# A transformer block's weight preparation: in a stage of its own, or spread over the end of the attention and the start of the feed-forward

## The diff under test

The two code blocks become one, and every buffer gets an address by hand, so that the feed-forward part's buffers lie where attention buffers have become free. The loads of its weights wait for single attention events (the last projection, the last product with the values, the last output product) instead of the block's end. The quantisation of the first weight is cut into pieces that VectorE does in the attention's last eight steps. Two folds, the transposes of the quantised weight and the first batch's quantisation are done in the two steps that drain the attention; the other folds and splits go into iterations 0 and 1 of the feed-forward pipeline, each waited for where it is first used. There is no `setup_done`. The arithmetic is the same.

```diff
+        wq_raw = at("wq_raw", 19.5, [P, KC, REP * P])        # attention
+        raw = at("raw", 19.5, [P, KC, HID])                  # feed-forward, same place
...
@@ SyncE
-            sp.wait_ge(z.acc_done, STEPS)
+            sp.wait_ge(z.wq_lo, NG)
+            sp.wait_ge(z.wq_hi, NG)
+            sp.dma_start(raw[:, :, :], io["w0"]).then_inc(f.w0_in, 16)
+            sp.wait_ge(z.kv_proj, STEPS)
+            sp.dma_start(w2_raw[:, :, :], io["w2"]).then_inc(f.fold_in, 16)
+            sp.dma_start(cwt_raw[:, :, :], io["cwt"]).then_inc(f.fold_in, 16)
+            sp.dma_start(wa_raw[:, :, :], io["wa"]).then_inc(f.wa_in, 16)
...
+            sp.wait_ge(z.pv_tile, STEPS * NT)
+            sp.dma_start(we_raw[:, 0:KC, :], io["we0"]).then_inc(f.we_in, 16)
...
+            sp.wait_ge(z.wo_done, STEPS)
+            sp.dma_start(four_raw[:, :, :], io["fourier"]).then_inc(f.four_in, 16)
...
+            sp.wait_ge(f.pe_fold, KC)
+            sp.dma_start(wb_raw[:, :, :], io["wb"]).then_inc(f.wb_in, 16)
...
@@ VectorE
+            def w0_piece(n, place):
+                c = (n.k - (STEPS - 8)) // 2
+                if 0 <= c < KC:
+                    if n.k % 2 == 0:
+                        (w0_first, w0_scale, w0_exponent)[place](c)
+                    else:
+                        (w0_round, w0_back, w0_clamp)[place](c)
...
             def step(n, before, prev, cur, nxt):
...
+                    w0_piece(n, 0)
                     top(n, 0)
...
+                if n.k == STEPS:
+                    q_scale(0)
...
+                w0_piece(n, 1)
+                if n.k == STEPS:
+                    wc_lo(0)
+                    q_round(0)
...
+                w0_piece(n, 2)
...
             run(dve, step)
+            wa_lo()
+            wc_lo(1)
+            a_lin0(0)
+            q_scale(1)
...
@@ TensorE
                     turn_probs(n0, 1, cur)
+                    if n.k == STEPS:
+                        fold(0)
                     values(n0, 0)
...
+                if n.k == STEPS + 1:
+                    a_quantised(0)
+                    fold(1)
...
+                if n.k == STEPS:
+                    turn_w0()
                 if prev:
                     turn_probs(n0, 4, cur)
                     values(n0, 3)
+                if n.k == STEPS:
+                    router_weight()
...
             run(pe, step)
-            pe.wait_ge(z.setup_done, 1)
-            a_quantised(0)
             a_lin0(0)
-            for s in range(NB + 3):
+            fold(2)
+            a_x1(0)
+            fold(3)
+            a_w1(0)
+            turn_lora()
+            a_y(0)
+            fold_lora()
+            a_wr(0)
+            a_wa(0)
+            fold_bias()
+            a_quantised(1)
+            a_lin0(1)
+            for s in range(1, NB + 3):
...
+                if s == 1:
+                    fold_fourier()
                 if a < NB:
                     a_x1(a)
...
+                if s == 1:
+                    fold_encoder()
                 if a < NB:
                     a_w1(a)
...
+                if s == 1:
+                    fold_third()
```

More of the change, by code:

```diff
@@ new lines, with part, program, semaphore @@
+WEIGHTS = ("wc0", "wr", "wa", "wc1", "wc2", "wc3", "wx", "la", "lb", "wb", "we0", "we1", "ag", "l3b")
+def part(name):
+    return WEIGHTS.index(name) + 1
+KB = 1024
+FIRST = 16512
+def program(nc, io):
+    with ExitStack() as ctx:
+        def semaphore(name):
+            return ctx.enter_context(nc.semaphore(name))
+        def at(name, offset, shape, dt=F32):
+            return nc.alloc_sbuf_tensor_at(name, shape, dt, offset=FIRST + int(offset * KB))
+        small_at = [int(16.75 * KB)]
+        def small(name, shape, dt=F32):
+            place = small_at[0]
+            size = int(np.prod(shape[1:])) * 4
+            small_at[0] += (size + 31) // 32 * 32
+            assert small_at[0] <= 19.5 * KB
+            return nc.alloc_sbuf_tensor_at(name, shape, dt, offset=FIRST + place)
@@ L196, in attention @@
[L196 to L204, removed]
+        acc = at("acc", 0, [P, NB, HID])
+        ident = at("ident", 16, [P, P])
+        identb = at("identb", 16.5, [P, P], BF16)
@@ new lines, in program @@
+        nbias = small("nbias", [P, 2, REP])
+        lsum = small("lsum", [P, 2, REP])
+        rsum = small("rsum", [P, 2, REP])
+        len_i = small("len_i", [P, NB], I32)
+        len_f = small("len_f", [P, NB])
+        pos_f = small("pos_f", [P, NB])
+        cols = small("cols", [P, 3])
+        table = small("table", [P, NB * CT], I32)
+        table_f = small("table_f", [P, NB * CT])
+        rows = small("rows", [P, NB, CT], I32)
+        one_i = small("one_i", [P, CT], I32)
+        half_pi = small("half_pi", [P, 1])
@@ new lines, in _ @@
+            sp.dma_start(wb_raw[:, :, :], io["wb"]).then_inc(f.wb_in, 16)
+            sp.wait_ge(f.pe_fold, KC + 2)
+            sp.dma_start(l3a_raw[:, :, :], io["l3a"]).then_inc(f.l3a_in, 16)
+            load_residual(3)
+            sp.wait_ge(f.pe_four, 3)
+            sp.dma_start(bias3[:, :], io["bias3"].rearrange("(a b) -> a b", a=1).to_broadcast([P, HID])).then_inc(f.bias3_in, 16)
+            sp.dma_start(l3b_raw[:, :, :], io["l3b"]).then_inc(f.l3b_in, 16)
+            for s in range(2, NB + 3):
+                if s >= 3:
+                    sp.wait_ge(f.out_sb, s - 2)
+                    sp.dma_start(io["out"][s - 3], osb[:, :]).then_inc(f.out_sent, 16)
+                if s + 2 < NB:
+                    load_residual(s + 2)
@@ L339, in _ @@
             run(pool, step)
+            gather_w1(0)
+            gather_lora()
+            split_w1(0)
+            for s in range(NB + 3):
+                a, b, d = s, s - 1, s - 3
+                if a + 1 < NB:
+                    gather_w1(a + 1)
+                if 0 <= d < NB:
+                    bias_3(d)
+                if a + 1 < NB:
+                    split_w1(a + 1)
+                if 0 <= b < NB:
+                    bias_2(b)
         @block.scalar
@@ new lines, in lb_hi, with wb_hi, we_hi @@
+            def lb_hi():
+                act.wait_ge(f.pe_fold, KC + 1)
+                act.activation(lbc[:, 0, :], up, ACT.Copy, scale=2.0)
+                act.activation(lbx[:, 0, :], up_t[:, 0:NX], ACT.Copy, scale=2.0).then_inc(f.high, 1)
+            def wb_hi():
+                act.wait_ge(f.wb_in, 16)
+                act.wait_ge(f.pe_fold, KC + 2)
+                hi(wb[:, 0, :, :], wb_raw[:, :, :], f.high)
+            def we_hi(half):
+                act.wait_ge(f.we_in, 32)
+                hi(we[:, 0, half * KC:(half + 1) * KC, :], we_raw[:, half * KC:(half + 1) * KC, :], f.high)
@@ L456, in _ @@
             run(act, step)
+            a_quantised(0)
+            wc_hi(1)
+            wc_hi(2)
+            a_x1(0)
+            wc_hi(3)
+            wx_hi()
+            a_y(0)
+            lora_hi()
+            a_y_turned(0)
+            lb_hi()
+            b_exp(0)
+            w1_hi(1)
+            a_quantised(1)
+            wb_hi()
+            for s in range(1, NB + 3):
+                a, b, c, d = s, s - 1, s - 2, s - 3
+                if 0 <= d < NB:
+                    d_lora(d)
+                if a < NB:
+                    a_x1(a)
+                if s == 2:
+                    l3b_hi()
+                if 0 <= b < NB:
+                    b_gated(b)
+                if s == 1:
+                    four_copy()
+                if a < NB:
+                    a_y(a)
+                if 0 <= c < NB:
+                    c_mix(c)
+                if a + 1 < NB:
+                    w1_hi(a + 1)
+                if s == 1:
+                    we_hi(0)
+                if a < NB:
+                    a_y_turned(a)
+                if 0 <= b < NB:
+                    b_x2(b)
+                if s == 1:
+                    we_hi(1)
+                if a < NB:
+                    b_exp(a)
+                if 0 <= b < NB:
+                    b_lora(b)
+                if s == 1:
+                    ag_hi()
+                if a + 1 < NB:
+                    a_quantised(a + 1)
+                if 0 <= c < NB:
+                    d_x3(c)
+                if 0 <= b < NB:
+                    c_exp(b)
         @block.vector
@@ new lines, in folded_biases, with wb_lo, we_lo @@
+            def folded_biases():
+                dve.wait_ge(f.pe_fold, KC + 2)
+                dve.wait_ge(f.bias2_in, 16)
+                dve.tensor_tensor(bias2[:, :], mix0, bias2[:, :], ALU.add)
+                dve.tensor_copy(biasx[:, :], mix1[:, 0:NX]).then_inc(f.bias_sb, 1)
+            def wb_lo():
+                dve.wait_ge(f.high, part("wb"))
+                lo(wb[:, 1, :, :], wb_raw[:, :, :], wb[:, 0, :, :], f.low)
+            def we_lo(half):
+                dve.wait_ge(f.high, part(f"we{half}"))
+                lo(we[:, 1, half * KC:(half + 1) * KC, :], we_raw[:, half * KC:(half + 1) * KC, :],
+                   we[:, 0, half * KC:(half + 1) * KC, :], f.low)
```

(244 more changed lines are left out.)

1343 lines of the change are left out of this document (553 added, 790 removed).

## The computation

```python
x = x + mx_linear(attention(x), L0_weight, L0_bias)      # input and weight quantised to fp8 in blocks of 32
x = x + experts64(x @ L1_weight[adapter].T)              # low-rank experts, top 16 of 64, gated
x = x + lowrank16(x @ W.T + b + lora(x))                 # base_w(y) + base_b, top 2 of 16, gated
x = x + fourier(x @ B_sel.T @ A_sel.T)                   # W_base(y) + b_base + fourier update
# x: 8 batches of 128 tokens x 512; attention: 32 query heads in 8 groups of 4, 512 cached keys + 128 new
```

## The kernel as it stood

| | |
|---|---|
| time, median of 3 (lowest, highest) | 1649.19 us (1647.52, 1649.69) |
| profiled execution: its time, its span | 1649.09 us, 1647.3 us |
| mean granted TensorE clock, share of full | 0.939 |
| TensorE busy, 8130 matmuls | 1458.0 us, 89% |
| VectorE busy | 1190.0 us, 72% |
| ScalarE busy | 946.1 us, 57% |
| GpSimd busy | 621.1 us, 38% |

### Its profile

One profiled execution on the slowest core, in us unless ns is written; L12 is line 12 of the kernel. 1 busy time (PEld: TensorE's weight loads), 2 busy tenths in 40 slices (PEclk: granted clock), 3 DMA queues, 4 the chain that ended last, 5 costly groups with the idle time before them and its releaser, 6 DMA issues. The chain is left out here.

```text
span 1647.3 us, 24108 instructions
## 1 busy us (share of the span) xinstructions
PE 1458.0 (89%) x8130; PEld 1230.3 (75%) x8130; DVE 1190.0 (72%) x2783; ACT 946.1 (57%) x2290; POOL 621.1 (38%) x596
## 2 busy tenths in 40 slices
PE   4899999999999999999999999999982465999996
PEld 3688888878888878887888878788872233788875
DVE  7877877777777778777787777787765416677752
ACT  5677766767766777677677667676750211223211
POOL 5435443554444454435544444544300002323200
PEclk9999999999999999999999999999986686899997
DMA  4301110111111011101110110010001322011100
GB/s 138 115 27 65 35 55 27 65 41 44 33 65 52 27 65 39 52 26 65 55 33 30 65 52 29 25 39 26 26 1 66 141 83 102 30 61 52 39 14 14
DMA packets 25500, 83.08 MB, mean 50 GB/s; under 512 B 7185, under 2 KB 8081, under 8 KB 21153
## 3 DMA queue, kind: packets, MB, share of 16 engines
q0 software_dynamic: 13600, 42.48, 8.2%
q1 hardware_dynamic: 11152, 38.90, 6.8%
q10 hardware_dynamic: 624, 0.15, 0.0%
HBM read 79.41 MB, written 2.10 MB: 49 GB/s over the span
## 5 line engine op out<-in xcount | busy, mean ns | idle before, releaser
L547 DVE CUSTOM_DVE_ANT_0 prob<-S,mask,rms 128x640 f32<-128x640 f32 x256 | 225.6, 881 | 159.4 <-PE S L660 159.2
L286 POOL DMA_INDIRECT kv_raw<-in_kv,rows x256 | 277.6, 1085 | 126.3 <-issue 62.5
L660 PE MATMUL S<-kT,qT 128*128 128x320 f32 x1536 | 285.3, 323 | 29.3 <-DVE kT L576 28.0
L660 PEld LDWEIGHTS S<-kT,qT 128*128 128x128 f32 x1536 | 244.8, 195 | 64.0 <-issue 50.8
L370 ACT ACTIVATE pT<-T 128x512 fp32r<-128x512 f32 x320 | 188.7, 590 | 168.6 <-PE T L682 168.5
L695 PE MATMUL O<-pT,vc 128*128 128x512 f32 x768 | 245.7, 429 | 20.2 <-DVE pT L537 20.1
L537 DVE TENSOR_TENSOR pT<-T,pT 128x512 fp32r<-128x512 f32 x320 | 220.5, 689 | 41.6 <-ACT pT L370 40.1
L300 POOL TENSOR_TENSOR vc<-kv_raw,vc 128x512 fp32r<-128x512 f32 x64 | 84.3, 1317 | 430.8 <-ACT vc L399 430.8
L711 PE MATMUL M<-wq,xT 128*128 128x512 f32 x768 | 210.9, 423 | 18.4 <-DVE wq L477 13.4
L375 ACT ACTIVATE prob<-prob,nbias 128x640 f32<-128x640 f32 x256 | 211.7, 827 | 17.5 <-DVE nbias L547 11.1
L682 PE MATMUL T<-ident,prob 128*128 128x128 f32 x1280 | 197.7, 278 | 2.1 <-DVE prob L561 2.1
(11 more groups left out here) (296 smaller groups left out, 2320.4 us busy)
## 6 DMA issues: line engine op xcount, KB each, us to landing
wq_raw<-in_wq SPq DMA_DIRECT2D x8, 1024.0 KB, 4.7
wo_raw<-in_wo SPq DMA_DIRECT2D x8, 1024.0 KB, 4.8
wkv_raw<-in_wkv SPq DMA_DIRECT2D x8, 512.0 KB, 3.3
kv_raw<-in_kv,rows POOLq DMA_INDIRECT x256, 3.1
raw<-in_w SPq DMA_DIRECT2D x3, 1024.0 KB, 5.2
res<-in_x SPq DMA_DIRECT2D x8, 256.0 KB, 2.9
out_x<-osb SPq DMA_DIRECT2D x8, 256.0 KB, 2.8
wo_raw<-in_xT SPq DMA_DIRECT2D x4, 256.0 KB, 7.2
```

The costliest lines, as they stand in the source:

```text
L286: pool.indirect_dma_start(kv_raw[:, n.par, t, :], None, io["kv"], bass.IndirectOffsetOnAxis(ap=rows[:, n.c, t:t + 1], axis=0))\
L547: dve.tensor_tensor_reduce(prob[:, n.par, h, :].rearrange("p (a k) -> p a k", a=2), S[:, h % 2, :, 0:HALF], mask[:, n.c, :].rearrange("p ( ...
L660: ins = pe.matmul(S[:, h % 2, half, 0:HALF], qT[:, a, h * P:(h + 1) * P], kT[:, b, half * HALF:(half + 1) * HALF], start=(a == 0 and b == ...
```

## On the chip

| | before | after |
|---|---|---|
| time, median (lowest, highest) | 1648.88 us (1647.52, 1649.69), 4 runs | 1557.79 us (1555.35, 1560.05), 4 runs |
| profiled execution: its time, its span | 1649.09 us, 1647.3 us | 1555.35 us, 1553.6 us |

The account below looks back on a forecast made before the run. Where the change acts, a serial chain, not an engine, was taken to bound the kernel. 1649 - 116 + 12 + 6 + 9 + 11 = 1571 us, less 4 for the clock: 1567 us, range 1545 to 1592.

Parts of the forecast that it names:

- Almost all of the 116 us leaves the path.: Between the feed-forward part's first load and the first batch's first product: almost all 116 us of serial preparation goes.
- Quantising in the last eight attention steps costs 12 us.: Last eight attention steps: VectorE's pieces, about 24 us, stand ahead of operations TensorE awaits, 1.5 us a step: 12 us.
- Folds and transposes in the drain cost 6 us.: Draining attention: two folds and some transposes, 13 us, go where TensorE is idle 2.64 us in 20: plus 6 us.
- Folds in iteration 0 cost 9 us, in iteration 1 11 us.: Iteration 0: four folds, 17 us, add 9; iteration 1: third block's folds, about 9 us, and late splits add 11.
- A higher clock is worth 4 us.: Transition to the feed-forward part: a TensorE that hardly pauses keeps a higher clock, taking off some 4 us.
- The way to a slower kernel: Loads find places free no earlier than the attention's end, preparation stays serial: about 1670 us; chance of slower 0.02.

## Looking back

### Why the prediction was right, and which of its sizes were off

Forecast were 1567 us, between 1545 and 1592; measured 1557.79 us, 91 us less than before instead of 82.

The main cause of the outcome is that the serial preparation between attention and feed-forward part, 121.06 us from the attention's last accumulation to the first batch's first eviction, shrank to 3.49 us, while its work cost only 25 us elsewhere. Undone step by step, the change gives back its gain in three parts. With the late folds and splits in one piece ahead of the first batch the kernel took 1577.6 us, so interleaving them with the first batches is worth 20 us. With the quantisation, the first folds and the loads also behind the attention it took 1606.4 us: starting loads and work beside the attention's last steps is worth 29 us. With the loads made to wait for the work ahead of them it took 1655.7 us, no less than the 1650.4 of the kernel before: that transfers do not wait for buffers or for earlier work is worth most of the remaining 44 us. These waits were longer than the old ones (46.8 us of transfers in the chain of waits against 32.5), so up to some 9 us of the 44, as an estimate, may belong to the single block itself.

- **"Almost all of the 116 us leaves the path."** Right: from the last accumulation to the first eviction 117.6 of 121.06 us left it. But the prediction took them as one block. Some 32 us of them were transfers standing in line. With all preparation still behind the attention, but the loads issued together, 8.4 us of transfers were left, so most of that part needs no overlap with the attention at all.
- **Quantising in the last eight attention steps costs 12 us.** This size was off: 6.8 us. With the pieces taken out of the steps and done in one go in the drain, the steps ran at their old pace (187.75 us for ten, 187.89 before) and the drain grew by 19.8 us. VectorE's idle time took up most of the 24 us, its busy share rising from 30.95 of 40 to 18.48 of 20 us; a 1.5 us delay per step was too much.
- **Folds and transposes in the drain cost 6 us.** Measured 7.8.
- **Folds in iteration 0 cost 9 us, in iteration 1 11 us.** Measured 5.3 and 5.4 us, off by 3.7 and 5.6. TensorE took the folds of iteration 0 at 31.03 us busy of 33, at granted clock 1.00, where before the iteration ran at 0.71 with TensorE busy for 14.76 of 24.5 us. With the late folds and splits taken out of both iterations these took 22.15 and 24.85 us, 7.2 and 6.3 us less than in the changed kernel. The reason that the prediction gave, folds standing in order between the links of the batch's chain, is there: 8.9 us of folds (3.44 + 0.85 + 3.70 + 0.87) stand in the chain of iteration 0. Beside them stand long VectorE pieces, an addition of 4.57 us and in iteration 1 a split of 4.86 us. But the old iterations held such waits too, so these do not explain the growth, and which part of the price was too high stays open.
- **A higher clock is worth 4 us.** The prediction worked this out from no row, and no run shows it as a gain by itself. Dummy matmuls that raised the clock of the old preparation's waits from 0.50 to between 0.77 and 0.85 gave a ratio of 1.0002 (0.9986 to 1.0017). The old path waited there for transfers and VectorE; in the first fold and in iterations 0 and 1 these dummies did not raise the clock. In iteration 0 the clock does show in TensorE's own time: batch 0's product of twelve matmuls took 4.42 us of the chain at granted clock 0.67 before and 2.80 us at 1.00 after. This is contained in the 5.3 us by which iteration 0 grew, and how much of the 4 us it makes good stays open. What follows iteration 1 got 1.6 us shorter.
- **The way to a slower kernel**, loads that find their places free too late, did not come about: batch 0's first product stands 3.49 us behind the last accumulation.

The failed step is the pricing of the moved work: 12 + 6 + 9 + 11 = 38 us were counted, 6.8 + 7.8 + 5.3 + 5.4 = 25 us measured. Those 13 us too many, less the 4 us taken off for the clock, are 9 us, and by about as much the forecast lies above the median, inside its range. That the 4 us for the clock, which no run shows as a term of its own, made the miss smaller is luck.

### What to carry to other kernels

A stage that prepares weights through two buffers pays for its transfers in line: here 44 of 91 us came off with the whole preparation still behind the stage ahead, once the loads went out together into buffers of their own, and were lost again when the loads were made to wait. Cut into pieces, work given to an engine with slack cost a fraction of its duration (24 us of VectorE cost 6.8 us in steps where it was busy 31 of 40 us); the same work in one piece, in the drain behind these steps, cost 19.8 us there. Cut and place were changed together, so their shares are not separated. A low granted clock in a stretch where TensorE waits for others is a symptom there, and raising it brought nothing.

### What the runs showed of the hardware that was not expected

VectorE instructions with both operands in SBUF stood still while GpSimd worked on SBUF. The timeline of the kernel after, VectorE and GpSimd lines:

```profile
1285.52 0.32 DVE L1196 TENSOR_TENSOR w_low<-coef 128x160 f32<-128x160 f32 x1
1285.77 4.50 POOL L565 TENSOR_TENSOR w<-raw,w 128x2048 fp32r<-128x2048 f32 x1 [22.08 <-ACT w L689]
...
1285.88 4.57 DVE L1197 TENSOR_TENSOR w_low<-w_low,coef 128x160 f32<-128x160 f32 x1
```

Two additions of the same shape follow each other on VectorE: the first takes 0.32 us, the second, begun 0.11 us after GpSimd's split, 4.57 us, and ends 0.18 us after it. The split of the experts' weight at 1306.07, again beside a GpSimd split (1304.25, 4.53 us), took 4.86 us, where splits of the same size without one took 2.28. The Trainium skill, "SBUF — State Buffer", section "Who interferes with whom", states that a VectorE instruction with two SBUF inputs contends with a GpSimd instruction that reads SBUF. The same page of the Trainium skill, section "Summary: rules for kernel authors", adds that the second one to issue fully blocks until the first finishes. The trace agrees with both, with 4.57 against 0.32 us. An operation with a single tensor operand waited as well: in the kernel before, at 1381.79, one took 3.71 us beside a GpSimd split of 4.54 us begun at 1380.67, where it took 0.43 us at 1360.68. The prediction counted no such wait for the moved work, but its old iteration 0 of 24 us already contains that one.
